# End of a graph layer: one residual sum in three on VectorE, one normalisation in three on Pool, constant products on TensorE

**Trace summary.** One profiled execution on the slowest core, in us unless ns is written; L12 is line 12 of the kernel. 1 busy time (PEld: TensorE's weight loads), 2 busy tenths in 40 slices (PEclk: granted clock), 3 DMA queues, 4 the chain that ended last, 5 costly groups with the idle time before them and its releaser, 6 DMA issues. The chain is left out here.

```text
span 3455.3 us, 60258 instructions
## 1 busy us (share of the span) xinstructions
PE 2833.0 (82%) x19203; PEld 2093.8 (61%) x19220; DVE 1982.5 (57%) x6763; ACT 1275.8 (37%) x3485; POOL 2463.5 (71%) x2238
## 2 busy tenths in 40 slices
PE   5989877888888759689977996777888875699995
PEld 4877655666666648444446774366666765466664
DVE  7888777777787739442243334343444564245557
ACT  5566676776877749200010002500111232001113
POOL 3888777786776667577747776777777774777773
PEclk9999999999999969899978997589999998699997
DMA  8787788888888879678846886755556554978884
GB/s 273 112 148 112 138 158 149 155 155 173 176 178 174 178 180 351 178 212 234 234 137 177 225 225 171 219 172 155 165 177 180 161 177 124 297 236 246 251 251 138
DMA packets 658436, 652.79 MB, mean 189 GB/s; under 512 B 87902, under 2 KB 606476, under 8 KB 656588
## 3 DMA queue, kind: packets, MB, share of 16 engines
q0 software_dynamic: 153600, 258.41, 36.6%
q1 hardware_dynamic: 430670, 331.83, 31.1%
q10 hardware_dynamic: 73854, 58.70, 5.4%
HBM read 434.19 MB, written 214.52 MB: 188 GB/s over the span
## 5 line engine op out<-in xcount | busy, mean ns | idle before, releaser
L1701 POOL DMA_INDIRECT A<-rows_buf,big x572 | 901.4, 1576 | 329.8 <-issue 146.9
L882 POOL DMA_INDIRECT rows_buf<-T,idx x888 | 849.6, 957 | 275.9 <-issue 270.7
L976 PE MATMUL PSA<-S,rows_buf 128*128 128x128 bf16 (+2 forms) x5904 | 584.9, 254 | 220.9 <-DMA rows_buf<-X,idx 103.8
L976 PEld LDWEIGHTS PSA<-S,rows_buf 128*128 128x128 bf16 (+2 forms) x5904 | 522.6, 142 | 305.1 <-DMA rows_buf<-X,idx 86.0
L882 POOL DMA_INDIRECT rows_buf<-X,idx x528 | 509.1, 964 | 160.9 <-issue 157.8
L1032 DVE TENSOR_TENSOR accT<-PSA,accT 128x256 f32 (+2 forms) x354 | 132.6, 375 | 837.3 <-PE PSA L976 832.5
L1556 DVE TENSOR_TENSOR accT<-PSA,accT 128x392 f32 (+5 forms) x366 | 239.7, 655 | 171.4 <-PE PSA L1491 55.3
L1394 PE MATMUL PSA<-XRS,rows_buf 128*128 128x256 f32 x1144 | 310.1, 395 | 4.3 <-ACT rows_buf L1406 4.3
L793 ACT ACTIVATE accT<-accT,vec 128x500 f32<-128x500 f32 (+3 forms) x26 | 17.7, 693 | 667.6 <-DVE accT L791 667.5
L1406 ACT ACTIVATE rows_buf<-PSA 128x512 f32<-128x512 f32 x286 | 168.2, 594 | 182.9 <-PE PSA L1394 179.1
L1394 PEld LDWEIGHTS PSA<-XRS,rows_buf 128*128 128x128 f32 x1144 | 207.6, 195 | 29.3 <-ACT rows_buf L1385 4.7
(11 more groups left out here) (315 smaller groups left out, 5794.3 us busy)
## 6 DMA issues: line engine op xcount, KB each, us to landing
XRS<-Ad SPq DMA_DIRECT2D x400, 256.0 KB
Ad<-accT SPq DMA_DIRECT2D x224, 196.0 KB
XRS<-in_xpad SPq DMA_DIRECT2D x192, 128.0 KB, 3.6
Awd<-accT SPq DMA_DIRECT2D x48, 392.0 KB, 3.5
A<-accT SPq DMA_DIRECT2D x9, 1600.0 KB
rows_buf<-T,idx POOLq DMA_INDIRECT x888
rows_buf<-A SPq DMA_DIRECT2D x24, 512.0 KB
accT<-A SPq DMA_DIRECT2D x24, 512.0 KB, 6.3
```

The lines of the kernel that those rows point to most:

```text
L882: s_hg[slot(i)][j // 2].on(pool.indirect_dma_start(Gv(slot(i), j), None, table, bass.IndirectOffsetOnAxis(idx[:, c:c + 1], 0)), 16)
L976: last = pe.matmul(PS[bank_of(i)][0:F, W * h:W * h + W], Gv(slot(i), j)[:, o:o + F], hits[:, i % SRING, j, :], start=j + part == 0, stop=j ...
L1701: s_k[n].on(pool.indirect_dma_start(A, bass.IndirectOffsetOnAxis(tgt[:, c:c + 1], 0), G[:, i % RING, j, :], None, compute_op=ALU.add), 16)
```

**Starting point.**

| what | us |
|---|---|
| median of 3 executions (lowest, highest) | 3453.97 (3446.76, 3459.93) |
| profiled execution, its own time | 3456.55 |
| its span | 3455.3 |
| busy over the span: TensorE, VectorE, ScalarE, Pool | 2833.0, 1982.5, 1275.8, 2463.5 |
| first and last VectorE product sum of the stage (start) | 2131.3, 2214.7 |

**Task.**

```python
def _L1_gnn_ref(node_features, edge_idx, W1, b1, g1, be1, W2, b2, g2, be2, Wfc, bfc):
    ...
    x = gcn_conv(x, src, dst, W1, b1, n)          # 6250 x 128
    x = jax.nn.relu(batch_norm(x, g1, be1))
    feats.append(x)
    x = gcn_conv(x, src, dst, W2, b2, n)          # 6250 x 64
    x = jax.nn.relu(batch_norm(x, g2, be2))
    feats.append(x)
    cat = jnp.concatenate(feats, axis=1)          # 256 + 128 + 64 columns
    return jax.nn.relu(cat @ Wfc + bfc)
...
    x = _layernorm(x + _L0_gnn_ref(...), axis=-1)
    x = _layernorm(x + _L1_gnn_ref(...), axis=-1)
    x = _layernorm(x + _L2_gnn_ref(...), axis=-1)
    x = _layernorm(x + _L3_gnn_ref(...), axis=-1)
```

**Patch.** Products by `keep_busy` are inserted in TensorE's order: 28 of a constant bf16 128 x 128 by 128 x 512 into a PSUM bank that nothing else uses at the time, ahead of `batch_norm`, and one behind each block's product. Of every three blocks, the one with t % 3 == 1 has its maximum with zero and its residual sum done by one VectorE instruction in place of two Pool instructions, and the one with t % 3 == 2 is normalised by Pool in place of ScalarE. Semaphores follow the engine that does the work.

```diff
@@ -211,6 +211,16 @@
 def taken(k, i):
 
     return sum(c % COPIES == k for c in range(CG * G0, CG * (G0 + i + 1)))
+
+
+class Either:
+
+    def __init__(self, most, third, which):
+        self.most, self.third, self.which = most, third, which
+
+    def of(self, engine, t):
+
+        (self.third if t % 3 == self.which else self.most).of(engine, t)
 
 
 class Count:
@@ -799,6 +809,12 @@
             s_bq.mark(b, ins)
 
         return scaled, stats
+
+    def keep_busy(bank, times):
+
+        for k in range(times):
+            pe.matmul(PS[bank][:, :].rearrange("p (k n) -> p k n", n=W), onesb[:, :], onesb[:, :].unsqueeze(1).broadcast_to([128, 512 // W, W]),
+                      start=True, stop=True)
 
     def batch_norm(F, vec):
 
@@ -2202,6 +2218,7 @@
            between={2: lambda: rounds_from(HWIN)}, hot=hot2, norm=slice_norm(x2T, 64, vec2))
     s_agg.by(sp)
     stored(sp)
+    keep_busy(6, 28)
     batch_norm(64, vec2)
     link(v.tensor_scalar(e1[:, :], e1[:, :], 1.0, None, ALU.add))
     s_d.by(sc)
@@ -2211,6 +2228,12 @@
         if t >= 4:
             s_pb.of(sp, t - 4)
         s_al[t % 4].mark(t, sp.dma_start(XS[0:rows(t), t % 4, :], X2[cols(t), :]), 16)
+
+    products_of_last = multiply(lambda t: [(accT[0:64, 1, cols(t)], Wf3[:, :])], lambda t: s_rl.of(pe, t // 4), s_pb)
+
+    def multiply_last(t):
+        products_of_last(t)
+        keep_busy(6, 1)
 
     def add_products(t):
         free(ZM, t)
@@ -2218,20 +2241,51 @@
         s_al[t % 4].of(v, t)
         s_pb.mark(t, v.tensor_tensor(zs(ZM, t), PS[2 + t % 2][0:rows(t), 0:D], XS[0:rows(t), t % 4, :], ALU.add))
 
+    s_zv, s_np = s_be, s_ga
+    summed, normed = Either(s_z, s_zv, 1), Either(s_nm, s_np, 2)
+
+    def residual_summed(t):
+        if t >= 4:
+            summed.of(sp, t - 4)
+        s_ld[t % 4].mark(t, sp.dma_start(XR[0:brows(t), t % 4, :], X1[bcols(t), :]), 16)
+
+    def store_normed(t):
+        normed.of(sp, t)
+        s_st[t % ZM].mark(t, sp.dma_start(X2[bcols(t), :], zs(ZM, t)), 16)
+
     def positive(t):
+        if t % 3 == 1:
+            return
         s_pb.of(pool, t)
         s_a1.mark(t, pool.tensor_scalar(zs(ZM, t), zs(ZM, t), 0.0, None, ALU.max))
 
     def with_residual(t):
+        if t % 3 == 1:
+            s_pb.of(v, t)
+            s_ld[t % 4].of(v, t)
+            s_zv.mark(t, v.scalar_tensor_tensor(zs(ZM, t), zs(ZM, t), 0.0, XR[0:rows(t), t % 4, :], ALU.max, ALU.add))
+            return
         s_a1.of(pool, t)
         s_ld[t % 4].of(pool, t)
         s_z.mark(t, pool.tensor_tensor(zs(ZM, t), zs(ZM, t), XR[0:rows(t), t % 4, :], ALU.add))
 
-    pipeline([(0, rectify(x2T, 64)), (0, residual(X1)), (0, rest_of_product),
-              (1, multiply(lambda t: [(accT[0:64, 1, cols(t)], Wf3[:, :])], lambda t: s_rl.of(pe, t // 4), s_pb)), (2, add_products),
+    to_norm = normalise(5, ZM, 0, summed, s_nm)
+    norm_by_act = to_norm[-1][1]
+
+    def norm(t):
+        if t % 3 != 2:
+            norm_by_act(t)
+            return
+        k, r = t % ZM, rows(t)
+        s_nr[0].of(pool, t)
+        s_np.mark(t, pool.tensor_scalar(zs(ZM, t), zs(ZM, t), rstd[0][0:r, k:k + 1], nmr[0][0:r, k:k + 1], ALU.mult, ALU.add))
+
+    pipeline([(0, rectify(x2T, 64)), (0, residual_summed), (0, rest_of_product),
+              (1, multiply_last), (2, add_products),
               (3, positive), (4, with_residual)]
-             + normalise(5, ZM, 0, s_z, s_nm)
-             + [(11, store(ZM, X2)), (11, transpose(lambda t: zs(ZM, t), s_nm)), (12, turned(accT, e1[:, 0:1]))])
+             + to_norm[:-1] + [(10, norm), (11, store_normed), (11, transpose(lambda t: zs(ZM, t), normed)), (12, turned(accT, e1[:, 0:1]))])
+    s_zv.by(sc)
+    s_zv.by(sp)
     prepare_turn(hot4, True)
 
     stored(pool)
```

**After the run.** The edit hardly moved the run time (+0.28%).

The changed kernel takes 3463.54 us (median of 32, 3455.95 to 3472.0) where the kernel before takes 3454.41 us (median of 32, 3446.76 to 3461.57): ratio 1.0028, 95% interval 1.0022 to 1.0035. That is 9 us slower, clear of the noise, though by less than 0.5%. The forecast was 13 us faster. The two profiled executions lie 12.0 us apart and not 9 (their spans are in the table), so numbers from the traces can show up to 3 us more than the medians.

A forecast was written before the change was run, and what follows sets the result against it. Pool (1.57 us a block) and half-clock TensorE (about 1.8) were taken to bound the 49-block stage; 1.48 us a block for 1.74 saved 49 x 0.26 = 13 us, giving 3441 us, 8 in 10 between 3427 and 3458.

The forecast's parts named there:

- TensorE must win too, which hangs on the clock: Blocks' stage: at full clock TensorE's 1.8 us a block become about 1.0, plus 0.2 for the constant product.
- The 28 products ahead: Ahead of the blocks: 28 constant products fit TensorE's idle stretch of some 9 us if they run at full clock.
- The other side: Clock stays at half: a block takes about 2.1 us, kernel ends near 3472 us; slower by over 0.5% had chance 0.10.
- The term 0.43 us for a constant product at half clock: Blocks' stage, if the clock stays at half: each constant product costs 0.43 us on the busiest engine.
- Pool comes to 1.33 us a block: Blocks' stage: losing a third of its two operations, gaining a third of normalisations, Pool falls from 1.57 to 1.33 us.
- I expect 1.48 us a block: Stage of 49 blocks: 1.74 us a block falls to 1.48, 49 x 0.26 = 13 us less, nothing given back in layer 2.
- the load limit from bytes: Blocks' loads: 393 KB a block, 242 GB/s a share of 0.78, so full DMA engines need about 1.27 us a block.

**Why the prediction was wrong.**

**The main cause.** One constant product behind each block's product did not keep TensorE at full clock, so it was paid at half clock on the engine that sets the step. A block went from 1.76 to 2.11 us of unbroken TensorE work, and the 49 product sums from 83.4 to 95.2 us. With the constant products put in alone, and the work shared among Pool, VectorE and ScalarE as before, the kernel took 1.0025 times the time before (1.0014 to 1.0036) and the same sums took 95.3 us. With them taken out, and the new sharing kept, it took 1.0002 times the time before (0.9993 to 1.0011) and 82.3 us. The full change measured 1.0028.

**"TensorE must win too, which hangs on the clock": the step that failed first.** The prediction counted on full clock, at which a block's TensorE work would shrink from 1.8 us to 1.0 plus 0.2 for the constant product. It named the condition and took it as likely. The 28 products ahead of the blocks raised the clock, and for nearly seven blocks it was full. From its rise at about 2130 us TensorE was busy nearly all the time by the record, with one idle gap of 0.55 us, and the clock fell all the same at about 2140.5 us. Nor was it the gap that kept it down: from 2141.3 to 2230 us TensorE had no idle time on record, and the clock stayed at half. The warning was in the profile before: TensorE recorded busy for 20.00 of 20 us, and granted half its clock. Recorded busy time had already failed to earn full clock there, so one more instruction a block was weak ground for expecting it. Three constant products a block did hold it for some 70 us, with TensorE recorded busy for 19.49 to 20.00 of 20 us, no more than with one.

The Trainium skill, page "TensorE: Matmul & The Clock Gate", section "What's actually happening", gives a busy engine 2.4 GHz and an idle one 1.2 GHz. By the record of this stage that does not come out: busy for all of 2172 to 2192 us, the clock stood at 1.2 GHz in both kernels. The fall behind a real idle stretch does agree: before the change the clock went down in the 12 us ahead of the blocks, in which TensorE worked 2.5 us.

**The other side was priced nearly right.** The prediction's way to a slower kernel was half clock in spite of the products, about 2.1 us a block and 3472 us. The block took 2.11 us. The total was 3463.54 us, less than that. In the trace 48 steps of 2.11 us would be 101.3 us and the sums took 95.2: the first ones ran fast, at full clock and with no transposes between them yet, a product and its constant product in 0.95 us. The kernel before needed 83.4 us against 48 x 1.76 = 84.5. The term 0.43 us for a constant product at half clock was a little too large in place: one added 2.11 - 1.76 = 0.35 us. By the timelines it held back the transposes by 0.40 us, and they in turn took 0.56 us up to the next product and not 0.61. Two more constant products added 2.97 - 2.11 = 0.86 us, 0.43 each. The Trainium skill, page "TensorE: Matmul & The Clock Gate", section "Back-to-back issue gap", gives N / 1.2 ns for the isolated gap of a matmul of N columns at half clock; for 512 columns that makes an estimate of 427 ns. The two further products agree with it, the first one with its 0.35 us does not.

**"Pool comes to 1.33 us a block": true and without effect.** At 0.85 + 0.73 us a block for its maximum and its residual sum (1.57), Pool's share fell as meant, and even further, since its normalisation took 0.56 us and not the 0.85 us that the maximum takes: (2 x 1.57 + 0.56) / 3 = 1.23 us. But with the new sharing alone Pool was busy 14.36 us in the middle 20 us (18.65 before), TensorE 20.00, and the time did not move. Pool was near its limit, and TensorE was at it.

**"I expect 1.48 us a block": not reached even with TensorE relieved.** The largest term that the prediction had worked out was Pool's 1.33 us; what it added to come to 1.48 stands on no row, and it was too little. With TensorE relieved by a short bf16 product, the sums took 81.6 us with the old sharing and 80.9 us with the new, waiting 28.5 and 26.1 us for loads. With three constant products a block, at full clock, a block took 1.69 us and VectorE waited 14.0 us for loads, though TensorE's own work was 1.60 us a block there. So behind TensorE's 1.76 us stood the loads at about 1.7, and the gain forecast was not to be had even by the new sharing with TensorE relieved, at 0.9986 of the time before (0.9974 to 0.9997). The prediction took the load limit from bytes, 1.27 us a block at full DMA engines. The measured limit came at a DMA share of 0.72 to 0.82. That points to the order of the loads and not to the bytes: the residual's load waits for the sum four blocks back, the partial product's load stands behind it in the same queue, and the store follows. With TensorE relieved and the old sharing the queue waited 9.6 us in 60 for just that sum, and a load took 3.0 us from issue to landing. That this order sets the 1.7 us is argued only: no run had more than four load buffers, or a second queue, and issuing a block's three transfers alone takes the queue some 1.2 us of that step.

**The 28 products ahead** had to fit an idle stretch of some 9 us. The prediction had them at full clock. They began at 2125.11 us, because they waited 2.53 us for VectorE, ran the first 5 us at half clock, and took 8.7 us. The first block's product began 2.6 us after the first rectified columns; before, it came 0.96 us after. This 1.7 us is too small to show in the time: with the 28 products and the new sharing, and none behind the blocks, the ratio was 1.0004 (0.9992 to 1.0016).

**What to carry to other kernels.**

Here the engine that was busy all the time at half clock set the step, and an instruction added to such an engine to win the clock is a bet: if the clock falls, nearly its full price stands on the step. Look first whether the engine already works without gaps at half clock; if so, being recorded busy is not enough to win the clock. Before moving work off the second busiest engine, relieve the busiest one in a trial kernel and read what ends its waits then: here waits for loads kept the block at about 1.7 us whichever way the work was shared, where bytes alone had given 1.27.

**What the runs showed of the hardware.**

- TensorE was recorded without a gap and granted 1.2 GHz for 47 us on end in the kernel before (2167 to 2214 us) and for 89 us in the changed one (2141 to 2230 us): fp32 products of 64 rows by 256 columns and fp32 transposes, without and with one bf16 product of 512 columns a block.
- 28 bf16 products of 512 columns in a row raised the clock in each of the kernels that had them, about 5 us after their start in the changed kernel (2125.1 to about 2130). Three a block held it through some 40 blocks. One a block did not hold it for more than seven (in the changed kernel) or eight (with the constant products put in alone). What exactly the chip counts is left open.
- The clock fell behind idle gaps of 0.55 us (one a block) and 1.57 us (three a block); with three a block a gap of 0.51 us at 2175.5 us left it at full. Which part the gaps had in the fall was not tested apart.
- Pool's multiply and add with two per-row scalars took 0.56 us for 128 x 256 fp32, less than its maximum with a constant (0.85 us) and its sum of two tensors (0.73 us).
